# Cross-attention probabilities: transposed by identity products on TensorE, or by VectorE and a trip through memory

**Trace summary.** The page is one execution under the profiler, slowest core; times in us unless marked ns, Lnnn a source line. Parts: engine busy times, 40 slices in busy tenths (PEclk is TensorE's granted clock), DMA queues, the critical chain, the costliest instruction groups (busy, mean ns, idle before and its releaser), DMA issues. The chain is left out here.

```text
span 2395.1 us, 75977 instructions
## 1 busy us (share of the span) xinstructions
PE 2339.8 (98%) x29216; PEld 2113.8 (88%) x29216; DVE 1563.0 (65%) x4602; ACT 1264.0 (53%) x2978; POOL 638.2 (27%) x490
## 2 busy tenths in 40 slices
PE   6999999999999999999999999999997899999998
PEld 5889999999999999999999999999995677788886
DVE  8756666666666566666656666666655766766657
ACT  3456565656666565665656566566554333333331
POOL 0034324323423432332343233233231100111110
PEclk9999999999999999999999999999997999999999
DMA  5432112111211211211121121121123011111101
GB/s 186 153 96 82 65 57 75 61 64 63 73 64 57 78 61 60 73 63 64 59 77 64 57 79 60 60 69 67 64 73 115 18 54 50 38 42 43 43 32 54
DMA packets 80781, 162.38 MB, mean 68 GB/s; under 512 B 10196, under 2 KB 26580, under 8 KB 80724
## 3 DMA queue, kind: packets, MB, share of 16 engines
q1 hardware_dynamic: 80724, 161.59, 20.0%
HBM read 136.39 MB, written 25.17 MB: 67 GB/s over the span
## 5 line engine op out<-in xcount | busy, mean ns | idle before, releaser
L175 POOL TENSOR_TENSOR split_lo<-raw,split_hi 128x512 fp32r<-128x512 f32 x256 | 336.3, 1335 | 1205.3 <-DVE raw L159 1179.8
L673 ACT ACTIVATE b_sm<-b_sm,b_low 128x257 f32<-128x257 f32 x512 | 254.9, 500 | 136.0 <-DVE b_low L747 135.9
L681 ACT ACTIVATE b_sm<-b_sm,b_rinv 128x256 f32<-128x256 f32 x512 | 219.1, 500 | 203.8 <-DVE b_rinv L761 203.8
L747 DVE CUSTOM_DVE_ANT_0 b_sm<-b_ps,b_mask 128x257 f32<-128x257 f32 x512 | 189.8, 421 | 185.8 <-issue 185.8
L957 PE MATMUL b_ps<-split_hi,wk_hi 128*128 128x256 f32 x1024 | 291.9, 285 | 3.1 <-DVE b_kt L900 3.1
L957 PE MATMUL b_ps<-wv_hi,split_hi 128*128 128x256 f32 x1024 | 292.8, 286 | 0.0
L957 PE MATMUL b_ps<-wv_hi,split_lo 128*128 128x256 f32 x1024 | 287.0, 280 | 1.7 <-DVE b_kt L788 1.7
L957 PE MATMUL b_ps<-wv_lo,split_hi 128*128 128x256 f32 x1024 | 287.6, 281 | 0.0
L957 PE MATMUL b_ps<-split_hi,wk_lo 128*128 128x256 f32 x1024 | 287.0, 280 | 0.0
L957 PE MATMUL b_ps<-split_lo,wk_hi 128*128 128x256 f32 x1024 | 286.5, 280 | 0.0
L691 ACT COPY b_pt<-b_ps 128x512 f32<-128x512 f32 x256 | 137.9, 591 | 248.7 <-PE b_ps L1001 248.7
(11 more groups left out here) (198 smaller groups left out, 6107.8 us busy)
## 6 DMA issues: line engine op xcount, KB each, us to landing
raw<-ctx_dram SPq DMA_DIRECT2D x128, 514.0 KB, 4.1
b_mask_raw<-mask_dram SPq DMA_DIRECT2D x256, 64.2 KB, 1.8
a_x<-x_dram SPq DMA_DIRECT2D x8, 1024.0 KB, 5.2
b_qt<-q_scratch SPq DMA_DIRECT2D x64, 128.0 KB, 2.1
b_x<-x_dram SPq DMA_DIRECT2D x32, 256.0 KB, 4.4
x_scratch<-b_x SPq DMA_DIRECT2D x32, 256.0 KB, 2.2
raw<-x_scratch SPq DMA_DIRECT2D x8, 1024.0 KB, 5.7
raw<-x_scratch SPq DMA_DIRECT2D x32, 256.0 KB, 2.6
```

Of the source, the lines that this page charges most:

```text
L175: pool.tensor_tensor(w["x_lo"][par][i], w["x_sum"][i], w["x_hi"][par][i].bitcast(F32), ALU.subtract).then_inc(w["x_lo_done"], 1)
L673: act.activation(sm[:, h, g, :], sm[:, h, g, :], ACT.Exp, bias=low[:, h, g:g + 1], scale=-1.0, accum_out=rsum[:, h, g:g + 1]).then_inc(exp ...
L681: i = act.activation(sm[:, h, g, 0:NK], sm[:, h, g, 0:NK], ACT.Copy, scale=rinv[:, h, g:g + 1])
L747: dve.tensor_tensor_reduce(sm[:, h, g, :], ps[:, SC[g], 0:KEYS], mask[:, h, :], -1.0, FAR, ALU.add, ALU.min, low[:, h, g:g + 1]).then_inc( ...
```

**Starting point.**

- time, median of 3 runs: 2397.99 us (2397.27 to 2399.36)
- the profiled execution, its own time: 2396.82 us, span 2395.1 us
- busy share of the span: PE 98%, PE's weight loads 88%, DVE 65%, ACT 53%, POOL 27%
- busy time from 800 to 1400 us: PE 600.00 of 600, DVE 385.69, ACT 365.29, POOL 205.88
- identity products (L1001): first and last start: 156.8 and 1813.5 us, 1024 of them
- ACT's copies of them (L691): 256, mean 591 ns, 137.9 us in all
- DMA: 162.38 MB, mean 68 GB/s, queues busy 20.0%
- granted TensorE clock: 0.991

**Task.**

```python
x: (128, 32, 512)    ctx: (128, 257, 512)    16 heads of 32

x = x + xattn(layernorm(x), ctx, ctx, mask, Wq, bq, Wk, bk, Wv, bv, Wo, bo)
x = x + self_attn(layernorm(x), Wqkv, Wout)
x = x + layernorm(x) @ W[idx] + b[idx]

def xattn(query, key, value, mask, ...):
    q = split_heads(query @ Wq + bq)
    k = split_heads(key @ Wk + bk)
    v = split_heads(value @ Wv + bv)
    scores = einsum('bhqd,bhkd->bhqk', q, k) / sqrt(32)
    p = softmax(where(mask == 0, -1e9, scores))
    return merge_heads(einsum('bhqk,bhkd->bhqd', p, v)) @ Wo + bo
```

**Modification.** Each batch's normalised probabilities are transposed by DVE in blocks of 32x32 (`turn`, four instructions), written to a scratch tensor in memory by one DMA of 128 partitions x 4 KB, and read back by four DMAs in pieces of 1 KB that put the keys of a batch on all 128 partitions (`move`). The identity products and ACT's copies out of PSUM go. SP does the moves in the order of its other work: the context load of a step comes behind the second move. The context matmuls (`values`) come after the fourth product of each half rather than the first, and DVE's steps are put in another order. The seven block sums stay on DVE.

```diff
-        pt = sb("pt", [P, 2, 2, D])
+        pt = sb("pt", [P, C, HG, 2, S])
+        turned = sb("turned", [P, C, HG, 2, S])
# SP
+            def move(b):
+                sp.wait_ge(turn_done, b + 1)
+                sp.dma_start(scr["p"].rearrange("g i k x -> (g i) (k x)"),
+                             turned[:].rearrange("p k j c q -> p (k j c q)")).then_inc(pt_out, 16)
+
+                wait(sp, pv_mm, b)
+                sp.wait_ge(pt_out, b * 16 + 16)
+                for k in range(C):
+
+                    sp.dma_start(pt[k * S:(k + 1) * S].rearrange("p g j c q -> p g (j c q)"),
+                                 scr["p"][:, :, k].rearrange("g i x -> i g x")).then_inc(pt_in, 16)
+
+            def step(p, par, attend=True, small=True, ahead=True):
+                if attend:
+                    move((p - 1) * 2 + 1)
+                if small:
+                    load_small(p + 1, 1 - par)
+                move(p * 2)
+                if ahead:
+                    load_ctx(p + 2, par)
...
             with sp.Fori(FIRST, LAST - 1) as i:
-                load_small(i * 2 + 2, 0)
-                load_ctx(i * 2 + 3, 1)
+                step(i * 2 + 1, 1)
                 residual_in(i)
-                load_small(i * 2 + 3, 1)
-                load_ctx(i * 2 + 4, 0)
+                step(i * 2 + 2, 0)
                 result_out(i)
# ACT
                     for g in range(C):
-                        i = act.activation(sm[:, h, g, 0:NK], sm[:, h, g, 0:NK], ACT.Copy, scale=rinv[:, h, g:g + 1])
-                    i.then_inc(norm_done, 1)
-
-                def pt_out(b, h, there):
...
-                        act.copy(pt[:, h, kc, :], ps[:, PT[kc], :]).then_inc(pt_evac, 1)
+                        act.activation(sm[:, h, g, 0:NK], sm[:, h, g, 0:NK], ACT.Copy,
+                                       scale=rinv[:, h, g:g + 1]).then_inc(norm_done, 1)
# DVE
+                def turn(b, h, there):
+                    if not there:
+                        return
+
+                    wait(dve, pt_out, b * 16)
+                    for j in range(HG):
+                        dve.wait_ge(norm_done, b * 4 + (j + 1))
+                        i = dve.transpose(turned[:, :, j].rearrange("p k c q -> p c k q"),
+                                          sm[:, h, j, 0:NK].rearrange("p (c k q) -> p c k q", c=2, q=S))
+                    i.then_inc(turn_done, 1)
...
                 mask_rows(b1, 1, attend)
-                out(b0, 0)
                 second_sum(0)
                 third_sum(0)
+                inverse(b1, 1, attend)
                 mask_next()
-                inverse(b1, 1, attend)
+                combos((0,))
                 block_11(0)
-                combos((0, 1))
+                out(b0, 0)
+                turn(b1, 1, attend)
                 block_10(0)
-                combos((2,))
                 block_01(0)
-                combos((3, 4, 5))
+                combos((1, 2, 3))
                 mask_rows(b2, 0, project)
-                out(b1, 1)
                 second_sum(1)
                 third_sum(1)
                 inverse(b2, 0, project)
+                combos((4,))
+                out(b1, 1)
+                combos((5, 6))
                 quad_split()
+                turn(b2, 0, project)
                 block_11(1)
-                combos((6,))
-                quad_bias()
                 block_10(1)
                 block_01(1)
+                quad_bias()
# PE
-                def transposes(b, h):
...
                 def values(h):
+                    b = b1 if h else b0
+                    pe.wait_ge(pt_in, (b + 1) * MOVED)
+
+                    if h == 0 or project:
+                        pe.wait_ge(masked, b * 4 + 8)
...
                 product(0, 0, outer_ready)
                 if attend:
-                    values(0)
                     scores(1 - par, 1)
-                for n in range(1, NP):
+                for n in range(1, 4):
                     product(0, n)
                 if attend:
-                    transposes(b1, 1)
+                    values(0)
+                for n in range(4, NP):
+                    product(0, n)
                 product(1, 0, inner_ready)
+                if project:
+                    scores(par, 0)
+                for n in range(1, 4):
+                    product(1, n)
                 if attend:
                     values(1)
-                if project:
-                    scores(par, 0)
-                for n in range(1, NP - 1):
+                for n in range(4, NP - 1):
                     product(1, n)
                 if attend and par == 0:
                     out_projection()
                 product(1, NP - 1)
-                if project:
-                    transposes(b2, 0)
# program
+    scr_p = nc.dram_tensor("p_scratch", [C, S, C, 8 * S], F32, kind="Internal").ap()
```

More of the change, by code:

```diff
@@ L536, in phase_b @@
         SC = (4, 5, 6, 7)
-        PT, VALUES, OUT = (SC[0], SC[1]), (SC[2], SC[3]), SC[2]
+        VALUES, OUT = (SC[2], SC[3]), SC[2]
+        MOVED = C * 16
         AFTER = slice(KEYS, KEYS + P)
@@ L551, in phase_b @@
         inv_done, norm_done = sem("inv_done"), sem("norm_done")
-        pt_mm, pt_evac = sem("pt_mm"), sem("pt_evac")
+        turn_done = sem("turn_done")
+        pt_out, pt_in = sem("pt_out"), sem("pt_in")
         pv_mm, o_done = sem("pv_mm"), sem("o_done")
@@ L593, in _ @@
             load_ctx(1, 1)
-            for p in range(2):
-                load_small(p + 1, 1 - p % 2)
-                load_ctx(p + 2, p % 2)
+            step(0, 0, attend=False)
+            step(1, 1)
             residual_in(0)
-            load_small(3, 1)
-            load_ctx(4, 0)
+            step(2, 0)
             result_out(0)
             with sp.Fori(FIRST, LAST - 1) as i:
-                load_small(i * 2 + 2, 0)
-                load_ctx(i * 2 + 3, 1)
+                step(i * 2 + 1, 1)
                 residual_in(i)
-                load_small(i * 2 + 3, 1)
-                load_ctx(i * 2 + 4, 0)
+                step(i * 2 + 2, 0)
                 result_out(i)
-            load_small(PAIRS - 2, 0)
-            load_ctx(PAIRS - 1, 1)
+            step(PAIRS - 3, 1)
             residual_in(QUADS - 2)
-            load_small(PAIRS - 1, 1)
+            step(PAIRS - 2, 0, ahead=False)
             sp.wait_ge(x_done, PAIRS * NP)
@@ L617, in _ @@
             residual_in(QUADS - 1)
+            move(B - 3)
             sp.wait_ge(x_lo_done, PAIRS * NP)
             sp.dma_start(w["staging"][0], io["wqkv"][0]).then_inc(w["w_in"][0], 16)
+            move(B - 2)
             sp.wait_ge(sc_mm, PAIRS * 8)
             sp.dma_start(w["staging"][1], io["wqkv"][1]).then_inc(w["w_in"][1], 16)
+            move(B - 1)
             result_out(QUADS - 1)
@@ L703, in step @@
                 highs((0,))
-                pt_out(b1, 1, attend)
                 first_read(1)
@@ L708, in step @@
                 first_block(1)
-                highs(range(1, 5))
-                pt_out(b2, 0, project)
-                highs(range(5, NP))
+                highs(range(1, NP))
                 if not project:
@@ L729, in _ @@
             loop = [None]
-            def in_count(p):
-                return p * 32 + 32
             def step(p, par, attend=True, project=True, ahead=True):
@@ L742, in mask_rows @@
                         dve.wait_ge(mask_ready, p + 1)
-                    wait(dve, pt_mm, (b - 1) * 2)
+                    wait(dve, turn_done, b - 1)
                     for g in range(C):
@@ L826, in combos @@
                             dve.wait_ge(x_lo_done, (p + 1) * NP)
-                            dve.wait_ge(ctx_in, in_count(p + 1))
+                            dve.wait_ge(ctx_in, p * 32 + 64)
                         combine(dve, w, p + 1, 1 - par, n)
@@ L968, in outer_ready @@
                     pe.wait_ge(cd_out, p * 4)
-                    pe.wait_ge(pt_evac, b0 * 2 + 2)
                     pe.wait_ge(masked, b1 * 4)
@@ L982, in inner_ready @@
                     if attend:
-                        pe.wait_ge(pt_evac, b1 * 2 + 2)
                         pe.wait_ge(masked, b1 * 4 + 4)
@@ L1012, in values @@
                                               v[:, 2 * h + kc, f:f + DK],
-                                              pt[:, h, kc, j * P + g * S:j * P + (g + 1) * S],
+                                              pt[:, g, j, kc, :],
                                               start=(kc == 0), stop=(kc == 1))
@@ L1561, in program @@
     scr_x2 = nc.dram_tensor("x2_scratch", [QUADS, P, D], F32, kind="Internal").ap()
+    scr_p = nc.dram_tensor("p_scratch", [C, S, C, 8 * S], F32, kind="Internal").ap()
     scr = {
+        "p": scr_p,
         "q": scr_q.rearrange("(s a) p n -> s a p n", s=NSUP),
```

**Predicted.** The loop through the context load, 25 to 26 us a pair, was to bound the kernel above TensorE's 24.5 us floor: 101 us saved, about half given back in stalls, some 8 us more at the end, giving 2350 us, range 2293 to 2420.

**Effect.** The kernel now needs 3.3% more time.

The changed kernel takes 2477.15 us (2476.81 to 2477.58, four runs), the kernel before beside it 2398.51: slower, ratio 1.0328 with a 95% interval of 1.0310 to 1.0346.

A forecast was written before the change was run, and what follows sets the result against it.

The forecast's parts named there:

- The saving: TensorE in stage b: removing the identity products saves 0.79 us a batch, 101 us for 128 batches.
- a floor of 24.5 us a pair: TensorE's time for a pair in stage b without the identity products, down from 26.1 us.
- about half given back: Stage b: stalls of TensorE were to return about half of the 101 us saved.
- The transposes and the moves: Transposes about 0.35 us each on DVE, 2.8 us a pair; write and read back 3 to 4 us each.
- the loop: Context load, block sums, transposes, write, next context load: 25 to 26 us a pair, above TensorE's floor.
- the term that was put at nothing: DVE's order of work: 19.6 of 24.5 us a pair still fits, order tighter, with no time charged.
- the danger: SP issues the context load after the second move's write; context lands 1 to 2 us after DVE wants it.
- the forecast of a faster kernel: Whole kernel: faster with chance 0.70, within 0.2% 0.07, slower 0.23.
- The strongest way to the other side: DMAs running together slow each other: loop 27 us, kernel about 2450 us; no own chance, slower overall 0.23.
- The end of the stage: End of stage b, where no product hides a move: some 8 us more.

**Why the prediction was wrong.**

**The main cause of the measured 79 us** is the end of VectorE's work in every second step, where it prepares a quad's output (a quad is two pairs of batches): it splits the context output in a high and a low part for the output projection, adds the bias to the residual, and adds the projection's result to that, the residual sum. The change forms the last block sum before the output split, which starts GpSimd's subtractions earlier, and puts the bias sum behind the last block of values. The split's low part and the bias sum, each with two inputs in SBUF, now run beside GpSimd: 1.67 and 1.44 us in place of 0.69 and 0.68. The bias sum stands with the residual sum between the end of TensorE's last product of one step and the end of its first of the next, where nothing covers it once the identity products are gone. TensorE waits 51.9 us in all for the residual sum and 25.3 us for the split. With the bias sum moved ahead of the last two block sums the kernel took 2433.8 us, with the split moved there as well 2387.3 us, against 2477.2: 90 us from the place of two operations.

TensorE's stretches, from start to start in a steady quad of the profiled executions, add up to that. The first product of the quad's following pair, in which the residual sum is waited for, takes 3.40 us in place of 1.58, the product ahead of the output projection 2.35 in place of 1.42, the projection 2.90 in place of 2.79, and the lower clock, which comes in some quads only, costs 0.57 on average. With the two operations moved, the first of these is 1.92 us and the others are as before or gone: 3.11 us a quad, 54.59 less 51.48. Of it, an estimate puts 0.76 us to the longer bias sum and 0.93 to the longer low part, since with GpSimd held back until the split was done the product ahead of the projection took 1.41 us. The rest is mostly the bias sum's own 0.68 us in that place and the clock.

The order alone does not explain the loss. With the same order at the step's end put into the kernel before, with its identity products, that kernel took 2406.3 us, 8 more: the low part took 1.68 us, but TensorE did not wait for it, and the first product of the following pair took 1.86 us. The residual sum costs more in the changed kernel as the identity products no longer cover it and the bias sum meets GpSimd there. The low part can reach TensorE there since the context matmuls come later, 4.6 us ahead of the output projection in place of 8.6; that is argued and was not tested by itself.

**The saving was right as a term and wrong as a net.** The prediction took 0.79 us a batch for the removed identity products, 101 us in all or 3.16 us a quad, and a floor of 24.5 us a pair. They went. But the context matmuls, no longer beside the scores, make TensorE change kind twice more in a pair: the product ahead of each context group takes 1.53 us from start to start where it took 1.44, the one behind 1.51 or 1.52 where it took 1.40 or 1.42. That is 0.2 us for each of four groups, 0.8 us a quad. With the two operations out of the way a quad still took 51.48 us, against 52.20 before: three quarters of the 3.16 us a quad stayed given back. Beside the 0.8 it is 0.8 us of waiting for a block of values behind a transpose (2.14 in place of 1.42 us, and 0.1 in the product after it), 0.5 us at the two places where the scores wait for their keys (1.82 and 1.87 in place of 1.59 both), and 0.3 us at the residual sum (1.92 in place of 1.58). So about half given back, as the prediction had it, would have been too little even without the main cause, but 2387.3 us lies inside its range of 2293 to 2420; the 90 us of the two operations do not.

**The transposes and the moves were priced well.** Foreseen were 0.35 us for a transpose and 19.6 us of DVE work a pair. Measured were four transposes in 1.41 us and 436.7 of 600 us, 19.9 us a pair at 27.3 us. The write landed in 2.6 us and the reads in 2.9, issued over 1.8 us, about 7 us in all as foreseen, and TensorE waited for them only 12 us in four places. With transposes of an eighth of the size the kernel took 2473.0 us, so their time was not the main cause; the 0.8 us a quad at the block of values went with it, and the clock, below, took as much back.

**The step that failed is the loop, and beside it the term that was put at nothing.** The prediction let the context load, issued behind a move, set the pace through the chain of block sums, transposes and write, and took TensorE's stalls, half of the 101 us, from there. DVE did wait for the context, 55.6 us, in 34 of the 64 steps and for 1.6 us on average, as foreseen. But that wait was slack: it grew to 95.7 us with the bias sum and the split moved, where the kernel took 2387.3 us. With the load put ahead of the move, DVE's wait went and the kernel took 2536.8 us, as the write now queued behind 1 MB of context and TensorE waited 61.2 us for the probabilities. The order of SyncE that the prediction held for the danger was the better one. Of DVE's own order the prediction said that the work "still fits, but its order is now tighter", judged by 19.6 of 24.5 us, and gave that no time. That order, with GpSimd beside it, cost the 90 us, which is what turned the forecast of a faster kernel into a slower one.

The sum itself, 2398 less half of 101 and 8 more, is 2355 us where 2350 was stated, which changes nothing.

**The strongest way to the other side** was named as DMAs that slow each other, a period of 27 us a pair and 2450 us. The period was 27.3 us, but for another reason, so that this rival came near the time by luck: the memory traffic doubled to 140 GB/s and the context landed in 4.8 us in place of 4.1, but TensorE waited for DMAs only 12 us.

**The end of the stage** was charged with 8 us for the last moves. The time behind the last output split was 578.6 us before and 577.8 after, and the time ahead of the first one grew from 201.8 to 205.5 us. The last quad before it took 52.35 us in place of 46.54, which is 3.4 us more than the 2.39 that a steady one loses. So the end cost about 3 us. A wait of 9 us for the last normalised probabilities stood there before as well.

**A smaller amplifier is the clock.** Behind the wait for the residual sum, 1.7 us a quad, the granted clock fell to 0.5 (1.2 in place of 2.4 GHz) for a few microseconds in 11 quads of the changed kernel, and in none of the steady stage before, nor with the bias sum moved. Each time, the scores and two products behind the wait took 5.1 us in place of 3.6, some 16 of the 79 us in all. With transposes of an eighth of the size it fell in 28 quads, and so those products took 0.8 us a quad more than in the changed kernel, which is what the two products in front of and behind the waited-for block had gained (2.14 to 1.42 and 1.52 to 1.42 us).

The Trainium skill states in "SBUF — State Buffer", section "Who interferes with whom", that a VectorE instruction with two SBUF inputs contends with a GpSimd instruction that reads SBUF, and the second to issue waits. The trace agrees: in the timeline the low part starts at 970.00, 0.2 us behind a GpSimd subtraction of 1.33 us, and ends 0.55 us after that one does. It also shows the other order: in the kernel before, the bias sum started 0.24 us ahead of GpSimd's subtraction and kept its 0.68 us, and the subtraction took 1.59 us in place of 1.29. With GpSimd held back until the split was done, the same instruction at the same place took 0.69 us.

**What to carry to other kernels.**

Taking work from the engine that is always busy uncovers the other engines' chains that it covered: look at what must happen between its last instruction of one step and its first of the next, and count that chain anew without the removed work. When an operation with two SBUF inputs is moved, look at what GpSimd does at its new place, at what releases GpSimd, and at which of the two will start first. A wait of an engine that isn't the limit, as of DVE for the context here, is no loss until a variant shows that it moves the time.

**What the runs showed of the hardware that was not expected.**

- A 128x512 float32 sum or difference with both inputs in SBUF took 0.68 to 0.69 us alone, and the same when it started 0.24 us ahead of GpSimd's subtraction; when the subtraction had started first, or within 0.01 us, it took 1.4 to 1.8 us. GpSimd's three subtractions went from 3.79 to 4.25 us. The profile counts the waiting as DVE's busy time. A sum with one input in PSUM stayed at 0.69 us.
- Behind a wait of TensorE of 1.7 us, once in 54 us, the granted clock fell to 0.5 in 11 of 31 quads of one kernel and 28 of another; with the stretch around it at 1.92 us in place of 3.40 it never fell in the steady stage, though a wait of 1.4 us for the low part stood elsewhere in the quad.
- A 512 KB write behind two context loads of 514 KB on the same queue let its reader go after 6.0 us, 4.6 in the median, where it was 2.65 us without them.
